# Routing of the first mixture of experts moved into the first attention, one image behind it

## The chip, the core and the metric

One core of one Trainium2 chip runs the whole kernel in one launch. The metric is the device time of an execution in microseconds (us); the runs shown are repeated executions of the same program. A profiled execution adds a trace of every engine: PE (TensorE, with its weight loads PEld), DVE (VectorE), ACT (ScalarE), POOL (GpSimd), SP (SyncE, which issues transfers), and the DMA engines.

## The reference

Eight images of 128 channels and 32x32 positions (1024 tokens) pass four blocks, each added to its input:

```
x = x + attention(channel_norm(x))     # group norm, 8 heads of 16 channels, softmax over 1024 tokens, projection
t = t + moe0(token_norm(t))            # router: softmax of 8 scores, the 2 best experts per token, gates = their probabilities
x = x + linear_attention(channel_norm(x))
t = t + moe1(token_norm(t))
```

In `moe0` expert e computes `h = x w1[e] + b1[e]`, then `silu(h wg[e] + bg[e]) * (h wv[e] + bv[e])`, then `w2[e]` and `b2[e]`. Nothing stands between `w1` and `wg`, `wv`, so the kernel multiplies these once ("folding") and applies one matrix of 128x512 to the tokens.

## The kernel before, in words

The program is a row of stages, each a block with one instruction stream per engine; a barrier of all engines and a clearing of semaphores end each. In order: loading, `normalize_and_project` (queries, keys and values of every image to DRAM), `attention`, `route` (moe0), `experts`, `combine`, `project_qkv`, `convolve`, `attend_and_route` (linear attention with the routing of moe1 inside), `experts` again, `combine_and_store`.

**`attention`.** Softmax takes each row's maximum out of the exponent by three extra rows of the query matrix, so the maxima of image b+1 are computed while image b is attended to. That work is a list of units (`units_of`, with `units_before` for the counts): 128 "max" units (one PE matmul of 128x512, L434, one DVE reduction, L552), two "rows" units (the negated maxima are turned, split in three on POOL, L40 to L48, and sent by SP into the queries), and two "proj" units (six matmuls, L441 and L443; DVE adds the result to X, L568). Each unit uses one of three banks of PSUM in turn: PE fills it (`unit_filled`), DVE empties it (`unit_freed`), and PE waits before unit i until unit i-3 is freed. An image is 32 steps; in a step PE does two pairs of score matmuls (L486), some four units, and the weighing of values by the step before (L466); ACT does two exponentials of 128x1024 (L537). Steps 1, 9, 17 and 25 begin with the end of a quarter: ACT copies the sums (L517), DVE shuffles the denominators (L576), ACT takes their reciprocal (L523, L525), POOL divides (L620). The projection of image b-1 stands in steps 6 and 7 of image b. Image 0 has its maxima ahead, alone; image 7 has no more maxima to compute. Images 1 to 6 are three turns of a loop with two bodies; images 0 and 7 are written out.

**`route`.** For each image, channel-major: PE centres (L785) and averages squares (L793), ACT takes the reciprocal root, DVE multiplies, PE computes 8 scores per token (L811) and turns the tokens (L817), ACT writes the rows with room for gate and number. DVE runs a chain of 22 small dependent operations (softmax, best, second), PE counts how many tokens went to each expert before (45 small matmuls, L802 and L804), DVE makes the places, and POOL sends every 128 rows with one indirect transfer (L1005): 16 per image, 128 in all, each row to its place in DRAM. Once per image one expert is folded: PE turns `w1` (L761), multiplies (L767) and sums the biases (L774) from a source that SP loads (643 KB, two buffers). At the end DVE plans tiles of 256 tokens, and SP writes 15 blocks of blank rows (L1020 seven at fixed places, L1036 eight at places read from a register). POOL and SP wait at the end for all transfers.

**`experts`.** 71 tiles of 256 tokens. Per tile SP reads expert and place from a table and issues two transfers, biases (L1099) and rows (L1100), eight tiles ahead. POOL sends the results, two indirect transfers per tile.

**`attend_and_route`** does the second routing token-major already: tokens are turned, `bn_stats` (L2075) and `bn_aggr` (L2079) give mean and variance, the chain has 14 counted operations (L2114 to L2136), ranks take nine matmuls (L1895, L1897). The first routing after the change has this form, but tokens of one block of 128 are adjacent columns there, and every eighth column here (`chunk`).

Of the kernel before, what the change touches and what calls it, by code (L numbers as in the profile page):

```python
# [12 lines left out]
C = 128  # L13
# [282 lines left out]

STEPS = 32
# [25 lines left out]

def attention(nc, sb, sem, bank, w, X, XF, parts_dram, v_dram):

# [13 lines left out]
    rden = sb("rden", [C, HALF], F32)  # L339
# [7 lines left out]
    held, split_held = sem("held"), sem("split_held")  # L347
    LOADS = 16 * (len(Q_PARTS) + len(K_PARTS))

    def over_images(eng, first, body, last):  # L350
# [13 lines left out]
    def units_at(e, units):  # L364


        if len(units) < STEPS:
            return [(index, unit) for index, unit in enumerate(units) if e == (0 if unit[0] == "rows" else 6)]
        return list(enumerate(units))[e * len(units) // STEPS:(e + 1) * len(units) // STEPS]

    with nc.Block() as block:
        @block.sync
        def _(sp):
# [18 lines left out]

            def first():
# [21 lines left out]
            with sp.Fori(0, B // 2 - 2) as i:  # L415
                body(2 * i + 1, 1, True, True, True)
                body(2 * i + 2, 0, True, True, True)
            body(B - 3, 1, True, True, True)
            body(B - 2, 0, True, True, False)
            body(B - 1, 1, True, False, False)  # L420
            sp.wait_ge(rows_loaded, B * 96)

        @block.tensor
        def _(pe):
# [21 lines left out]

            def first():
                for index, (kind, k) in enumerate(FIRST_UNITS):
# [4 lines left out]
                    else:  # L453
                        rows(0, 0, 5 + index % 3)

# [15 lines left out]
            def body(b, before, par, base, prev, more):  # L471
                units = units_of(prev, more)
                for e in range(STEPS):
                    g, n, s = e // 16, e // 8 % 2, e % 8
                    now = units_at(e, units)
                    for pair in range(2):
# [12 lines left out]
                        for index, (kind, k) in now[:2] if pair == 0 else now[2:]:  # L489
# [4 lines left out]
                            elif kind == "rows":  # L494
                                rows(b if k else b + 1, k, slot)
                            else:
                                project(before, k, slot)
# [14 lines left out]
        def _(act):  # L512
# [6 lines left out]
            def reciprocal(b, q):  # L519
# [3 lines left out]
                act.activation(rden[:], den[:], ACT.Ln).then_inc(den_logged, 1)  # L523
                act.wait_ge(den_logged, b * 4 + q + 1)
                act.activation(rden[:], rden[:], ACT.Exp, scale=-1.0).then_inc(rden_ready, 1)  # L525

            def body(b, before, par, base, prev, more):
                for e in range(STEPS):
# [10 lines left out]
                    if e % 8 == 2 and (prev or e >= 8):  # L539
                        reciprocal(image, q)  # L540

            def last():
                numerators(B - 1, 3)
                reciprocal(B - 1, 3)

            over_images(act, lambda: None, body, last)

        @block.vector
        def _(dve):
# [14 lines left out]
            def add(b, n, slot, filled):  # L564
# [4 lines left out]
                                         op0=ALU.add, op1=ALU.add).then_inc(unit_freed, 1)  # L569

            def sums(b, q):

                dve.wait_ge(o_copied, b * 4 + q + 1)
                dve.wait_ge(den_logged, b * 4 + q)
# [3 lines left out]
            def first():  # L578
                for unit, (kind, k) in enumerate(FIRST_UNITS):
# [5 lines left out]
            def body(b, before, par, base, prev, more):  # L585
                units = units_of(prev, more)
                for e in range(STEPS):
                    for index, (kind, k) in units_at(e, units):
# [3 lines left out]
                        elif kind == "rows":  # L592
                            rows(b if k else b + 1, k, slot, filled)
                        else:
                            add(before, k, slot, filled)
# [3 lines left out]
            def last():  # L599
# [3 lines left out]
                dve.wait_ge(unit_freed, LAST + 2)  # L603
# [4 lines left out]
        def _(pool):  # L608
# [5 lines left out]
            def divide(b, q, used=None):  # L614
# [5 lines left out]
                pool.tensor_tensor(a[:, g, n * HALF:(n + 1) * HALF], o[:], rden[:], ALU.mult).then_inc(a_ready, 1)  # L620

            def first():
                pool.memset(ks[KB:KM, :, :, :], 1.0).then_inc(ones_set, 1)
                split_rows(0, 0, FIRST_UNITS.index(("rows", 0)) + 1)

            def body(b, before, par, base, prev, more):
# [4 lines left out]
                divide(b, 0, base + units.index(("proj", 1)) + 1 if prev else None)  # L631
                if more:
                    row_unit = units.index(("rows", 0))
                    divide(b, 1)
                    split_rows(b + 1, 0, base + row_unit + 1)
                else:
                    divide(b, 1)
                divide(b, 2)

# [1766 lines left out]
```

## Time and profile before

| | us |
|---|---|
| runs, median of 3 | 2379.47 |
| lowest, highest | 2376.33, 2383.52 |
| the profiled execution's own time | 2377.2 |
| its span, first to last instruction | 2375.4 |
| busy in the span: PE, DVE, ACT, POOL | 2007.2, 1442.6, 1130.7, 647.4 |
| mean granted clock of TensorE | 0.89 of 2.4 GHz |

Busy time is a sum over stages with different limits. A stage's limit is read from its own stretch, and from who waits for whom there. Matmul ends are modelled, so a busy PE is not PE at its peak.

### The profile page before, as it was taken

The page shows a single profiled execution, that of the slowest core. Times are in us where ns is not written, and L with a number is a line of the kernel's source. Part 1 is how long each engine was busy: PE and PEld are TensorE (multiplying, and loading weights), DVE is VectorE, ACT ScalarE, POOL GpSimd, SP SyncE. Part 2 cuts the span into 40 slices and gives each one's busy share as a digit, 9 for nine tenths or more (in the row PEclk, how much of TensorE's full clock was granted, in tenths as well). Part 3 has the DMA queues.
Part 4 walks back from the last instruction along what each step waited for, and adds up shares of the span by engine and source line. Part 5 has one row for each costly group of instructions (what it writes and reads, how often), then busy time and mean ns, then how long its engine had stood idle before and what let it go on. Part 6 is the DMA issues. An engine that isn't in the chain of part 4 may idle for free. (4 is left out here: it accounts for less than half of the span.)

```text
span 2375.4 us, 44410 instructions
## 1 busy us (share of the span) xinstructions
PE 2007.2 (85%) x13648; PEld 1113.1 (47%) x13649; DVE 1442.6 (61%) x3119; ACT 1130.7 (48%) x1707; POOL 647.4 (27%) x669
## 2 busy tenths in 40 slices
PE   5739999999999999978737999499667996399994
PEld 2421223222222322225526888356445664399993
DVE  4849888887888888214434666564234666244444
ACT  4630476766766667763214445054214554244443
POOL 0240000000000000015774566100000457455552
PEclk9965899999999999987768999599988996699996
DMA  3464223322223420012223333501201132232326
GB/s 122 177 191 67 45 30 61 56 28 47 28 46 42 59 46 2 1 61 76 86 69 93 106 103 91 194 36 42 70 20 36 51 120 81 84 93 89 89 76 221
DMA packets 113504, 180.17 MB, mean 76 GB/s; under 512 B 23296, under 2 KB 66560, under 8 KB 111040
## 3 DMA queue, kind: packets, MB, share of 16 engines
q1 hardware_dynamic: 94912, 138.22, 23.4%
q0 software_dynamic: 18432, 39.88, 4.9%
q8 instruction: 93, 1.52, 0.3%
q14 instruction: 67, 0.55, 0.1%
HBM read 99.02 MB, written 69.01 MB: 71 GB/s over the span
## 5 line engine op out<-in xcount | busy, mean ns | idle before, releaser
L552 DVE TENSOR_REDUCE mx<-bank 128x1 f32<-128x512 f32 x1024 | 634.1, 683 | 120.7 <-PE bank L434 120.5
L537 ACT ACTIVATE P<-bank 128x1024 f32<-128x1024 f32 x512 | 496.1, 1021 | 323.5 <-PE bank L486 323.1
L434 PE MATMUL bank<-ks,qs 96*128 96x512 bf16 x1024 | 368.9, 412 | 34.6 <-DMA ks<-qk_parts 29.8
L1223 POOL DMA_INDIRECT results<-yo,places x284 | 274.5, 967 | 252.6 <-DVE yo L1213 207.2
L486 PE MATMUL bank<-qs,ks 99*128 99x512 bf16 x1024 | 307.8, 384 | 9.6 <-issue 5.2
L1139 PE MATMUL bank<-xt,up 128*128 128x256 f32 x1136 | 280.7, 391 | 8.8 <-ACT up L1162 1.5
L466 PE MATMUL bank<-P,vt 128*32 128x512 f32 x2048 | 274.5, 608 | 0.7 <-ACT P L537 0.7
L2231 POOL DMA_INDIRECT dispatched<-planes,places x128 | 124.4, 972 | 424.7 <-DVE stats L2075 361.9
L1139 PEld LDWEIGHTS bank<-xt,up 128*128 128x128 f32 x1136 | 207.8, 193 | 45.3 <-issue 18.8
L434 PEld LDWEIGHTS bank<-ks,qs 96*128 96x128 bf16 x1024 | 100.2, 98 | 271.7 <-DVE mx L552 158.9
L486 PEld LDWEIGHTS bank<-qs,ks 99*128 99x128 bf16 x1024 | 77.3, 97 | 291.3 <-ACT P L537 204.1
L620 POOL TENSOR_TENSOR a<-o,rden 128x512 f32<-128x512 f32 x32 | 40.6, 1268 | 599.3 <-ACT rden L525 436.3
L1170 ACT ACTIVATE hidden<-bank,rec 128x256 f32<-128x256 f32 x284 | 125.4, 474 | 143.3 <-PE bank L1139 143.2
L1005 POOL DMA_INDIRECT dispatched<-rows,places x128 | 125.4, 979 | 65.8 <-issue 40.4
L1148 PE MATMUL bank<-planes,hidden 128*128 x1136 | 138.5, 275 | 0.7 <-DVE y L1208 0.7
L1148 PEld LDWEIGHTS bank<-planes,hidden 128*128 128x128 f32 x1136 | 132.5, 192 | 1.0 <-issue 0.9
L1208 DVE TENSOR_TENSOR y<-bank,rec 128x256 f32<-128x256 f32 x142 | 60.3, 425 | 104.9 <-PE bank L1148 104.9
L1122 PE MATMUL bank<-weights,xr 128*128 128x128 f32 x284 | 55.3, 277 | 79.8 <-DMA xr<-dispatched 79.8
L1659 PE MATMUL bank<-planes,bands 32*32 32x240 f32 (+2 forms) x3840 | 84.7, 395 | 39.2 <-issue 22.6
L1175 ACT ACTIVATE gate<-bank,rec 128x256 f32<-128x256 f32 x142 | 67.4, 474 | 101.5 <-PE bank L1139 101.5
L1202 DVE SCALAR_TENSOR_TENSOR hidden<-bank,rec,gate 128x256 f32<-128x256 f32 x142 | 68.7, 484 | 60.0 <-ACT gate L1175 49.6
L1680 DVE STREAM_TRANSPOSE planes<-out 128x1024 f32<-128x1024 f32 x24 | 43.7, 1886 | 94.8 <-ACT out L1672 94.8
(285 smaller groups left out, 2619.9 us busy)
## 6 DMA issues: line engine op xcount, KB each, us to landing
xr<-dispatched SPq DMA_DIRECT2D x142, 130.0 KB, 2.2
y<-results SPq DMA_DIRECT2D x64, 256.0 KB, 4.8
qk_parts<-parts SPq DMA_DIRECT2D x16, 768.0 KB, 4.9
qs<-qk_parts SPq DMA_DIRECT2D x96, 128.0 KB, 6.0
ks<-qk_parts SPq DMA_DIRECT2D x96, 128.0 KB, 6.6
v_turned<-vt SPq DMA_DIRECT2D x8, 1024.0 KB, 3.9
vt<-v_turned SPq DMA_DIRECT2D x8, 1024.0 KB
src<-e_to_fold SPq DMA_DIRECT2D x8, 643.0 KB, 3.9
```

Of the source, the lines that this page charges most:

```text
L434: pe.matmul(bank[:, slot, :], qs[0:KB, par, h, c * C:(c + 1) * C], ks[0:KB, par, h, half * HALF:(half + 1) * HALF], start=True, stop=True) ...
L466: ins = pe.matmul(bank[32 * j:32 * j + 32, 4, :], vt[:, par, s, head * VH:(head + 1) * VH], P[:, (2 * e + j // 2) % SLOTS, j % 2 * HALF:(j ...
L486: ins = pe.matmul(bank[:, 2 * pair + u, :], ks[:, par, head, s * C:(s + 1) * C], qs[:, par, head, n * HALF:(n + 1) * HALF], start=True, st ...
L537: act.activation(P[:, x % SLOTS, :], bank[:, 2 * pair:2 * pair + 2, :] .rearrange("p a t -> p (a t)"), ACT.Exp).then_inc(probs_ready, 1)
L552: dve.tensor_reduce(mx[:, k // 2, k % 2:k % 2 + 1], bank[:, slot, :], AX.X, ALU.max).then_inc(unit_freed, 1)
L1005: pool.indirect_dma_start(xd_dram, bass.IndirectOffsetOnAxis(places[:, p, q, c:c + 1], 0), rows[:, p, q, c, :], None).then_inc(sent[p], 16)
L1139: ins = pe.matmul(bank[:, 2 + f, 0:SLOT], up[:, p, f * C:(f + 1) * C], xt[:, p, :], start=True, stop=True)
L1148: ins = pe.matmul(bank[:, 6 + p, q * C:(q + 1) * C], hidden[:, p, f, q * C:(q + 1) * C], weights(e, W2 + f * C), start=(f == 0), stop=(f = ...
L1170: act.activation(hidden[:, p, f, :], bank[:, 2 + f, 0:SLOT], ACT.Gelu, bias=rec[:, r, f:f + 1]).then_inc(h_ready, 1)
L1223: pool.indirect_dma_start(yd_dram, bass.IndirectOffsetOnAxis(places[:, p, q:q + 1], 0), yo[:, p, q, :], None).then_inc(sent[p], 16)
L1659: ins = pe.matmul(sums[:, :, y0:y1], bands[rows, m * TAPS + dy, :], plane[:, :, y0 + dy - PAD:y1 + dy - PAD], start=(dy == DY_ORDER[0]), s ...
L2231: pool.indirect_dma_start(xd_dram, bass.IndirectOffsetOnAxis(places[:, p, q, k:k + 1], 0), rows[p][:, q, k, :], None).then_inc(sent[p], 16)
```

## The change

`attention` and `route` (for moe0) become one function, `attend_and_route_first`. While image b is attended to, image b-1 is routed: four units join the list, DVE's and POOL's small operations stand at fixed steps, and POOL sends the 16 blocks of rows at the end of its work for the image. Image 7 is routed behind the last step. POOL, not ACT, normalises the rows; POOL, not DVE, makes the places. The loop over images is written out. Folding moves into the maxima of image 0: POOL loads the source (one buffer, in the space of the exponentials), ACT copies, and the products go to DRAM; SP loads them back at the end of image 7 into the space of the normalised input, with the other expert matrices. Blank rows get one buffer of four blocks, filled four times. `experts` loads the biases with two transfers per tile.

```diff
+    if prev:
+        ...
+        at = 44 if more else 3
+        units[at:at] = [("turn", 0), ("turn", 1), ("logits", 0)]
+        at = 94 if more else 6
+        units[at:at] = [("ranks", 0)]
...
-        with eng.Fori(0, B // 2 - 1) as i:
-            body(2 * i + 1, 2 * i, 1, units_before(2 * i + 1), True, True)
-            body(2 * i + 2, 2 * i + 1, 0, units_before(2 * i + 2), True, True)
+        for b in range(1, B - 1):
+            body(b, b - 1, b % 2, units_before(b), True, True)
...
```

SP, behind the last image:

```diff
+            sp.wait_ge(unit_filled, LAST)
+            for e in range(E):
+                sp.dma_start(wres[:, e, 0:4 * C], folded[e, :, 0:4 * C]).then_inc(resident_loaded, 16)
...
+            for part in range(4):
+                sp.wait_ge(blank_ready, 2 * part + 2)
+                for u in range(E // 2):
...
+                        sp.dma_start(blank_rows_at(sp, n), blank[:, u]).then_inc(blanks_sent, 16)
...
```

PE, in the maxima of image 0, and two of its new units:

```diff
+                    if index % 16 == 6:
+                        turn_w1(index // 16)
+                    elif index % 16 == 9:
+                        multiply(index // 16)
+                    elif index % 16 == 10:
+                        sum_bias(index // 16)
+                pe.wait_ge(product_copied, 2 * E)
...
+            def turn(b, n, slot):
+                pe.wait_ge(X_added, 2 * b + 2)
+                for u in range(4):
+                    ins = pe.transpose(bank[:, slot, u * C:(u + 1) * C], chunk(b, 4 * n + u), w["ident"])
...
+            def ranks(b, slot):
+                pe.wait_ge(mask_ready, b + 1)
+                pe.matmul(bank[:, slot, 0:(G + 1) * E], w.before, flat(mask), start=True, stop=False)
+                for d in range(1, G + 1):
...
```

PE, behind the last step:

```diff
+                for n in range(2):
+                    turn(B - 1, n, n)
+                logits(B - 1, 2)
+                ranks(B - 1, 3)
...
```

ACT, in an image and in the maxima of image 0:

```diff
+                    if prev and e == 13:
+                        rstds(before)
+                    if prev and e == 18:
+                        exponentials(before)
...
+            def first():
+                for e in range(E):
+                    act.wait_ge(w1_turned, e + 1)
+                    act.activation(w1t, bank[:, 0, 0:2 * C], ACT.Copy).then_inc(w1_copied, 1)
...
+                act.wait_ge(fold_stored, 16 * E)
...
```

DVE:

```diff
+            def moments(b, n, slot, filled):
...
+                for u in range(4):
+                    dve.bn_stats(stats[:, 4 * n + u, :], bank[:, slot, u * C:(u + 1) * C]).then_inc(stats_part, 1)
+                dve.tensor_copy(outgoing[:, 4 * n:4 * n + 4, 0, 0:C], bank[:, slot, :].rearrange("t (q c) -> t q c", q=4)).then_inc(unit_freed, 1)
...
+            def set_places(b):
+                dve.wait_ge(located, (b + 1) * RANK)
+                dve.wait_ge(sent, b * SENDS)
+                dve.tensor_copy(places[:], place[:]).then_inc(placed, 1)
...
+                    if prev and e == 16:
+                        weigh_experts(chain(before, 0), before, base + units.index(("logits", 0)) + 1)
+                    if prev and e == 17:
+                        choose_best(chain(before, 4), before)
+                    if prev and e == 19:
+                        choose_second(chain(before, 8), before)
+                    if prev and e == 26:
+                        set_places(before)
...
```

POOL: normalising, the folding in the maxima of image 0, the end, and the order in an image:

```diff
+            def normalize(b):
+                pool.wait_ge(rstd_ready, b + 1)
+                pool.tensor_tensor(per["ms"][:], mv[:, :, 0], per["rs"][:], ALU.mult).then_inc(normed, 1)
...
+                        pool.tensor_scalar(outgoing[:, q, k, 0:C], outgoing[:, q, 0, 0:C], per["rs"][:, q:q + 1], per["ms"][:, q:q + 1],
+                                           ALU.mult, ALU.subtract).then_inc(normed, 1)
...
+            def first():
+                pool.memset(ks[KB:KM, :, :, :], 1.0).then_inc(ones_set, 1)
+                pool.wait_ge(ones_set, 1)
+                for e in range(E):
+                    if e:
+                        pool.wait_ge(fold_ready, e)
+                    pool.dma_start(source, to_fold[e]).then_inc(source_loaded, 16)
+                    if e:
+                        pool.dma_start(folded[e - 1], product).then_inc(fold_stored, 16)
+                    if e == 4:
+                        split_rows(0, 0, FIRST_UNITS.index(("rows", 0)) + 1)
+                    pool.wait_ge(product_copied, 2 * e + 2)
...
+            def last():
+                divide(B - 1, 3)
+                normalize(B - 1)
+                finish_rows(B - 1)
+                locate(B - 1, LAST + 6)
+                send(B - 1)
+                pool.wait_ge(unit_filled, LAST + 2)
+                for part in range(4):
+                    pool.wait_ge(blanks_sent, 16 * part * E // 2)
+                    pool.memset(blank, 0.0).then_inc(blank_ready, 1)
...
+                split_rows(b, 1, base + units.index(("rows", 1)) + 1)
+                if prev:
+                    divide(before, 3)
+                divide(b, 0, base + units.index(("proj", 1)) + 1 if prev else None)
+                if prev:
+                    normalize(before)
+                divide(b, 1)
+                if more:
+                    split_rows(b + 1, 0, base + units.index(("rows", 0)) + 1)
+                if prev:
+                    finish_rows(before)
+                    locate(before, base + units.index(("ranks", 0)) + 1)
+                divide(b, 2)
+                if prev:
+                    send(before)
...
```

SP in `experts`:

```diff
-                sp.dma_start(rec[:, r, :], bres[:, bass.ds(e, 1), :].rearrange("c o n -> c (o n)")).then_inc(loaded[r], 16)
+                sp.dma_start(rec[:, r, 0:4], biases[:, bass.ds(e, 1), :].rearrange("c o n -> c (o n)")).then_inc(loaded[r], 16)
+                sp.dma_start(rec[:, r, 4:], down_biases[:, bass.ds(e, 1), :].rearrange("c o n -> c (o n)")).then_inc(loaded[r], 16)
```

Not shown: `logits` (eight matmuls, tokens as weights), the chains' operations (4, 6 and 8 on DVE), `finish_rows` (2 on POOL) and `locate` (10 on POOL, each behind the one before), the plan of tiles (as before), and a division that writes the reciprocal over the denominators, for which DVE's shuffle now waits for POOL's last division.

## Rows read from the trace of the kernel before

**Rows 1.** Stretches: window, length, busy PE, PEld, DVE, ACT, POOL, clock, DMA share, GB/s.

```profile
179.00:255.00 76.00, 75.55 (x129) 13.38 (x128) 75.50 (x128) 0.00 (x0) 1.39 (x4) 0.50 0.58 85
353.00:451.00 98.00, 97.37 (x514) 28.97 (x511) 81.96 (x139) 67.37 (x76) 7.80 (x12) 1.00 0.31 44
...
1054.00:1254.00 200.00, 127.88 (x784) 88.12 (x784) 82.42 (x303) 47.45 (x74) 128.94 (x130) 0.70 0.27 87
```

**Rows 2.** Timeline, image 1: start, us, engine, line, operation, count [idle before <- releaser].

```profile
367.30 2.48 DVE L552 TENSOR_REDUCE mx<-bank 128x1 f32<-128x512 f32 x4 [0.44 <-PE bank L434]
```

**Rows 3.** Timeline of ACT: the copies that end a quarter, images 1 to 3.

```profile
431.08 0.60 ACT L517 ACTIVATE o<-bank 128x512 f32<-128x512 f32 x1 [0.53 <-PE bank L466]
...
455.34 0.60 ACT L517 ACTIVATE o<-bank 128x512 f32<-128x512 f32 x1 [0.63 <-PE bank L466]
...
531.51 0.60 ACT L517 ACTIVATE o<-bank 128x512 f32<-128x512 f32 x1 [0.53 <-PE bank L466]
...
560.61 0.60 ACT L517 ACTIVATE o<-bank 128x512 f32<-128x512 f32 x1 [1.68 <-PE bank L466]
```

**Rows 4.** Timelines of DVE and PE, maxima of image 0 and folding; one transfer of POOL.

```profile
243.90 12.64 DVE L552 TENSOR_REDUCE mx<-bank 128x1 f32<-128x512 f32 x21
...
1208.28 3.78 PE L767 MATMUL bank<-src,w1t 128*128 128x512 f32 x4 [0.58 <-DVE w1t L896]
...
1193.41 1.95 PE L774 MATMUL bank<-src 128*128 128x1 f32 x16 [2.30 <-DVE wres L900]
...
out<-done POOLq DMA_DIRECT2D x8, 512.0 KB, 6.0
```

**Rows 5.** Timelines of PE and DVE in the second routing.

```profile
1980.10 1.14 PE L1879 MATMUL bank<-weights,X 128*128 128x128 f32 x8
...
1957.68 1.68 DVE L2075 BATCH_NORM_STATS2 stats<-bank 128x6 f32<-128x128 f32 x8
1959.28 0.62 DVE L2079 BATCH_NORM_AGGREGATE mv<-stats 128x2 f32<-128x6 f32 x8
...
1961.30 3.94 PE L1887 MATMUL bank<-router,X 128*128 128x8 f32 x16 [0.93 <-ACT kT L1943]
...
1970.28 0.22 DVE L2120 TENSOR_REDUCE lmax<-logits 128x8 f32<-128x64 f32 x1
...
1972.90 0.23 DVE L2133 TENSOR_TENSOR second<-key,k 128x64 f32<-128x64 f32 x1
```

**Rows 6.** POOL: a send, the last division, and two lines' durations (min/median/max ns).

```profile
1248.02 0.96 POOL L1005 DMA_INDIRECT dispatched<-rows,places  x1 [0.31 <-issue]
...
1043.81 1.26 POOL L620 TENSOR_TENSOR a<-o,rden 128x512 f32<-128x512 f32 x1 [13.05 <-ACT rden L525]
...
L42 POOL TENSOR_TENSOR nm_rest<-nmT,nm_parts x16: 416/417/418, 220.6 to 965.2; 32x128 f32<-32x128 f32 x16
...
L620 POOL TENSOR_TENSOR a<-o,rden x32: 1261/1268/1273, 289.8 to 1043.8; 128x512 f32<-128x512 f32 x32
```

**Rows 7.** Timelines around the routing stage's two ends; the page's landing of blank rows.

```profile
1052.44 0.75 DVE L568 SCALAR_TENSOR_TENSOR X<-bank,weights,X 128x512 f32<-128x512 f32 x1 [1.82 <-PE bank L443]
...
1054.23 3.35 POOL L995 MEMSET blank<- 128x3900 f32 x1 [9.15 <-POOLq L2261]
...
1057.90 3.48 SPq L1020 DMA_DIRECT2D dispatched<-blank  x7
...
1219.59 8.07 SPq L1036 DMA_DIRECT2D dispatched<-blank  x8
...
dispatched<-blank SPq DMA_DIRECT2D x15, 130.0 KB, 2.1
...
1254.02 0.60 SPq L1099 DMA_DIRECT2D rec<-bres  x1
```

**Rows 8.** Timeline of SP in the first experts, one tile apart.

```profile
1401.45 0.49 SPq L1099 DMA_DIRECT2D rec<-bres  x1
...
1404.63 0.50 SPq L1099 DMA_DIRECT2D rec<-bres  x1
```

More of the change, by code:

```diff
@@ new lines, in attend_and_route_first @@
+    small = {n: sb(n, [C, G, E], F32) for n in
+             ("raw", "logits", "shifted", "e", "key", "without", "eq2", "best", "second", "slot", "at")}
+    four, two = sb("four", [C, G, 4], F32), sb("two", [C, G, 2], F32)
+    ranked = sb("ranked", [C, G + 1, E], F32)
+    per = {n: sb(n, [C, G], F32) for n in ("rs", "ms", "lmax", "k1", "l2", "k2", "e2", "esum")}
+    mask = sb("mask", [C, G + 1, E], BF16)
+    base, tiles, ends, pad = (sb(n, [C, E], F32) for n in ("base", "tiles", "ends", "pad"))
@@ L367, in units_at @@
         if len(units) < STEPS:
-            return [(index, unit) for index, unit in enumerate(units) if e == (0 if unit[0] == "rows" else 6)]
+            at = {"rows": 0, "proj": 6, "turn": 9, "logits": 9, "ranks": 22}
+            return [(index, unit) for index, unit in enumerate(units) if e == at[unit[0]]]
         return list(enumerate(units))[e * len(units) // STEPS:(e + 1) * len(units) // STEPS]
@@ new lines, in choose_second @@
+            def choose_second(then, b):
+                s, v = small, per
+                then(dve.tensor_tensor(s["eq2"][:], s["without"][:], wide(v["l2"]), ALU.is_equal))
+                then(dve.tensor_tensor(flat(s["eq2"]), flat(s["eq2"]), w["firstness"], ALU.mult))
+                then(dve.tensor_reduce(v["k2"][:], s["eq2"][:], AX.X, ALU.max))
+                then(dve.tensor_tensor(s["second"][:], s["eq2"][:], wide(v["k2"]), ALU.is_equal))
+                dve.tensor_tensor(mask[:, 0:G, :], s["best"][:], s["second"][:], ALU.add).then_inc(mask_ready, 1)
+                dve.wait_ge(exp_ready, b + 1)
+                then(dve.tensor_reduce(v["esum"][:], s["e"][:], AX.X, ALU.add))
+                dve.reciprocal(outgoing[:, :, 0, C:C + 1], v["esum"][:].unsqueeze(2)).then_inc(chosen, 1)
@@ new lines, in locate, with then @@
+            def locate(b, ranked_count):
+                done = [b * RANK]
+                s = small
+                def then(ins):
+                    ins.then_inc(located, 1)
+                    done[0] += 1
+                    pool.wait_ge(located, done[0])
+                pool.wait_ge(unit_freed, ranked_count)
+                then(pool.tensor_tensor(s["slot"][:], ranked[:, 0:G, :], base[:].unsqueeze(1).to_broadcast([C, G, E]), ALU.add))
+                then(pool.tensor_tensor(base[:], base[:], ranked[:, G, :], ALU.add))
+                if b:
+                    pool.wait_ge(placed, b)
+                for k, hot in enumerate(("best", "second")):
+                    then(pool.tensor_tensor(s["at"][:], s["slot"][:], s[hot][:], ALU.mult))
+                    over_experts(then, place[:, :, k:k + 1], s["at"], ALU.add)
@@ L622, in first, with send @@
+            def send(b):
+                pool.wait_ge(row_ends, 2 * b + 2)
+                pool.wait_ge(normed, 17 * b + 17)
+                pool.wait_ge(placed, b + 1)
+                pool.sem_inc(dma_held, 1)
+                for q in range(G):
+                    for k in range(2):
+                        pool.indirect_dma_start(xd_dram, bass.IndirectOffsetOnAxis(places[:, q, k:k + 1], 0),
+                                                outgoing[:, q, k, :], None).then_inc(sent, 16)
             def first():
@@ L1061, in experts @@
     sent = [sem("sent0"), sem("sent1")]
-    LOADS = 16 * 2
+    LOADS = 16 * 3
     def over_tiles(eng, turn, first, finish):
```

620 lines of the change are left out of this document (253 added, 367 removed).

## The prediction

> **What bounds the kernel now.** I read the table of stretches first, to give every stage its length and its limit. Three stretches matter [rows 1]: the maxima of image 0 (76 us), one image of the first attention (98 us), and the first routing, a stage of its own between attention and experts (200 us). In the routing no engine is full: PE 128 of 200 us, POOL 129. The timeline of POOL says what that is: 128 indirect sends, one each 0.96 + 0.31 = 1.27 us [rows 6], so 162 us, and the stage ends with them. In attention PE reads 97 of 98 us and DVE 82 [rows 1], but the timeline shows a ring: per step of four maxima DVE works 2.48 us and then waits 0.44 us for PE [rows 2], and PE in turn waits for a bank that DVE frees. A step is thus 2.92 us, and DVE work put into a step costs only what exceeds 0.44 us, while PE work costs nearly all of itself. In the maxima of image 0 DVE alone sets the pace, 21 maxima in 12.64 us, 0.60 each [rows 4], with TensorE's granted clock at 0.50 [rows 1], its 1.2 GHz level.
>
> **The change, part by part**, as microseconds against the profiled execution (2377.2, span 2375.4; 2.3 under the median of the three runs).
>
> *Routing stage gone, a tail put in its place.* Removed: 1054.0 to the first issue of the experts at 1254.0 [rows 1, 7]. What comes instead, on the clock of before: POOL ends the division of quarter 2 of image 7 at 1030.8 (1043.81 less 13.05 idle, [rows 6]). Now the 16 sends of image 6 stand there, 16 x 1.27 = 20.2 us, so the last division runs at 1051.0 and not 1043.8: 7.2 us late. The last addition to X ended at 1053.2 [rows 7], hence 1060.4. Then: two turned blocks 0.7 (eight transposes take 1.14 [rows 5], half of that exposed, and latency), eight bn_stats 1.7 and eight aggregations 0.6 [rows 5], two copies of 128x512 estimated at 0.65 each (a maximum of that size takes 0.60 [rows 4]), 0.7 for two tiny activations (estimate): 1065.4. On DVE 15 small dependent operations to the mask at 0.26 each (2.62 us for ten steps of the same chain in the second routing [rows 5]) make 3.9, ranks and their copy 1: 1070.3. POOL meanwhile normalises: 17 operations of 128 columns, for which the nearest row is 0.42 us (32x128, [rows 6]), 7.1 us: 1072.6; two more, then ten to locate, at the same 0.42: 1077.6; the places 0.3; 16 sends 20.2: 1098. Then the blank rows, four rounds that share one buffer: a memset of 1,040 columns (0.9, from 3.35 for 3,900 [rows 7]), a copy and gaps (0.45, estimate), the issues (3.48 for seven fixed, 8.07 for eight with a register [rows 7]) and the landing (2.1 by the median of [rows 7]): 4 x 1.35 + 11.5 + 4 x 2.1 = 25.3, to 1123.4. The stage end takes 2.7 (1254.02 less the last send's end at 1248.98 [rows 6, 7], less some 2.3 of landing): 1126. So -128 us. POOL's unknown prices set the ends: 0.24 each gives -133, 1.0 gives -111. The 32 loads of the expert matrices on SP (under 0.5 us of issue each, as the blanks) wait for PE's last unit of image 7 and then run beside its last ten steps: nothing; without that cover 15 us.
>
> *Images 1 to 6 carry the routing.* Steps 10 and 11 get two turned blocks and the logits. PE adds 1.14 for the transposes and between 1.95 (sixteen instructions that load 128x128 and stream one column [rows 4]) and 3.94 (the second routing's logits, from tokens that lie apart [rows 5]); here tokens are adjacent, so I take 1.95. DVE adds 1.7 + 1.3 + 0.6 + 0.2. Followed through the ring of three banks, this delays the loop by some 3.5 us, since PE's logits wait for the first copy and the next maxima for the second. The chain of choices adds 4, 6 and 8 operations of 0.26 to steps 16, 17 and 19: less the 0.44 of slack that is 0.6, 1.5 (the slack of step 17 is used by the shuffle already) and 1.6. Ranks and places 0.3. Sum 7.5 an image, 45 in all. Lower end: DVE's work all hidden, 3.5 of PE alone, 21; upper: nothing hidden, 12.2, 73. ACT adds under 1.3 us of tiny activations to 98 us of which it uses 67 [rows 1]: hidden. POOL adds 12 us of arithmetic and 20 of sends to 8 busy: the sends start at step 26 and end one step into the next image, before the division that waits behind them there; if they took twice as long the projection would wait.
>
> *Image 7* has no maxima; PE's additions show nearly in full: +4 (3 to 6).
>
> *Loops unrolled.* From quarter to quarter an image takes 24.3 us (431.08 to 455.34) and over a turn of the loop 29.1 (531.51 to 560.61) [rows 3]. Two turns go: -9.7. Images 0 to 2 run straight from code to code already, and no wait for code shows there, so I add none; one of 2 us an image would cost 10.
>
> *Folding during the maxima of image 0.* PE adds per expert two transposes, a product (3.78 us at 1.2 GHz, half of that at 2.4, [rows 4]) and the biases (1.95 at 2.4 GHz). DVE has three banks filled and one more unit between: 4 x 0.60 = 2.4 us of cover. Which level? The stretch stands at 0.50 with PE in steady but thin use; the fold makes it dense. I take the product at the low level and the biases at the high: 3.8 + 0.4 + 1.95 - 2.4 = 3.75, times 8 is 30. The first source is issued by POOL after its memset, into a queue of transfers still busy: 5. The last product is stored before the first exponential may write the same buffer: 3. Sum +38. Lower end, high level throughout: 1.65 x 8 = 13. Upper end: biases at the low level too, 5.7 x 8 = 46, plus those 8, plus the single source buffer: POOL's load of 643 KB, by the 6.0 us of a 512 KB transfer issued by POOL [rows 4], just about fits the twelve maxima (7.2 us) between two experts; 2 us late each time is 16. That is 70.
>
> *Experts.* SP issues a third transfer per tile, 0.5 us. A tile takes 3.18 us (1401.45 to 1404.63, [rows 8]) and SP runs eight tiles ahead, so even a loss of 0.14 us a tile would not use up the lead: only the first tile is later, 0.7 in each layer, +1.4 (0 to 9).
>
> Sum: -128 + 45 + 4 - 9.7 + 38 + 1.4 = -49, so 2328 for the profiled execution and **2330** as a median.
>
> A rule against the change: in the routing of before, DVE's small operations keep their 0.22 us beside POOL's sends, and the chain of the second routing its 0.26 [rows 5]. That says nothing of POOL arithmetic beside DVE. By the Trainium skill ("SBUF — State Buffer", Who interferes with whom) a DVE operation with two SBUF inputs and a GpSimd operation that reads SBUF lock each other out for the whole instruction. No row of before tests it for such pairs.
>
> **The rivals.**
> (a) *Lock-out of DVE and POOL.* If the two exclude each other, some ten choices in the tail each wait for one normalising operation (10 x 0.42 = 4 us), and in six images the division (1.27 [rows 6]) stops the chain once: 8. Then 2342. Against it: the 32 divisions ran beside DVE's maxima and shuffles at 1.261 to 1.273 [rows 6].
> (b) *Folding bound.* The clock stays at 1.2 GHz and the sources come late: +70 there, 2362. For it: 0.50 for all of the stretch; against: attention, with dense PE work, stands at 1.00 [rows 1].
> (c) *All hidden in the slack*: +13 and +21, 2281. For it 0.44 us idle in each of 32 steps; against, the chain is bunched in three of them.
> (d) *It does not hide the sends*: POOL, in order, is still sending when image b's projection needs a division. At 5 us in six images 2360. Against: 20 us fit in the seven steps from 26 to 33.
> (e) *Slower*: POOL's small operations are dear. They cost 29 p in the tail, and in an image DVE stops at step 26 for places that ten of them produce, starting at step 22.5, 10.7 us earlier: over p = 1.07 us every image halts. From p = 1.4 the gain is gone (29 x 1.0 + 6 x 3.3 = 49); at 1.6 it is 2396. For it: no row has POOL operations with broadcast or per-token factors, and the only row for such shapes is 0.42 [rows 6]; against: 512 columns cost 1.27.
>
> **How the numbers follow.** Forecast 0.40, (a) 0.12, (b) 0.20, (c) 0.11, (d) 0.05, (e) 0.12. A measurement of this kernel tells some 0.3% from no change, 7 us. Of (b), 0.08 lies with dearer images inside that band. So faster 0.80, same 0.08, slower 0.12. The range 2285 to 2375 leaves out (e) and the far ends of (b) and (c).
>
> **What would show it.** The first exponential of image 0 some 38 us later; a granted clock between 0.5 and 1 in the maxima; 107.9 us between the same quarters of two images, where 100.4 stood (431.08 to 531.51, [rows 3]); no long step between images 2 and 3 or 4 and 5; last addition to first expert load some 66 us; POOL's small operations near 0.42. Wrong would be: a maximum waiting for a source, DVE waiting for places at step 26, or a POOL operation over 1 us.

## The result, and the profile after

The changed kernel takes 2361.4 us (median of ten runs, 2358.4 to 2366.2) against 2380.7 for the kernel before on the same chip: a ratio of 0.992, with a 95% interval of 0.991 to 0.993. It is faster by 19 us (0.8%), where the forecast was 49. The profiled execution took 2360.2 us, with a span of 2358.0 against 2375.4, so the two spans differ by 17.4. That is what the table splits, by marks that stand in both timelines (the copies that end a quarter, the first issue of the experts, the end of the span).

| Term | forecast | measured |
|---|---|---|
| folding in the maxima of image 0 (to the first copy that ends a quarter, 283.18, then 337.35) | +38 | +54.2 |
| images 1 to 6, loops unrolled | +45 - 9.7 | +32.4 |
| image 7 | +4 | +3.0 |
| last such copy to the first issue of the experts | -128 | -120.7 |
| experts and all behind them | +1.4 | +13.7 |
| sum | -49.3 | -17.4 |

Two terms, folding and experts, hold 28.5 of the 31.9 us that are missing; the tail holds 7.3, and the images give 3.9 back.

**The maxima of image 0** answer to [rows 1], first group. The table of stretches of the kernel after, in pieces of 14 us (columns as there):

```profile
179.00:193.00 14.00, 3.80 (x7) 0.71 (x7) 4.28 (x7) 0.00 (x0) 0.00 (x0) 0.50 1.05 164
...
221.00:235.00 14.00, 13.44 (x40) 5.27 (x39) 10.09 (x18) 1.33 (x4) 1.31 (x3) 0.62 0.23 67
...
263.00:277.00 14.00, 11.46 (x38) 5.07 (x38) 9.41 (x16) 1.16 (x3) 1.29 (x3) 0.74 1.07 140
277.00:291.00 14.00, 5.10 (x9) 2.23 (x10) 2.32 (x4) 0.39 (x1) 0.00 (x0) 0.50 0.64 165
```

In the first and the last of these PE is busy for 3.80 and 5.10 of 14 us only, and in both the DMA engines are busy (share 1.05, and 1.07 running into 0.64). Between them PE is full (13.44 of 14) at a granted clock of 0.62: a mean over stretches at its two levels, 0.50 while it multiplies and 1.00 while it sums the biases, as the windows of these two pieces show:

```profile
208.62:212.24 3.62, 3.62 (x6) 1.37 (x5) 1.33 (x3) 0.00 (x0) 0.00 (x0) 0.50 0.00 0
212.44:214.28 1.84, 1.84 (x18) 1.80 (x17) 0.69 (x1) 0.43 (x1) 0.00 (x0) 1.00 0.00 0
```

The timelines say what ends each wait, PE first, then POOL's additions (one an expert):

```profile
179.16 3.80 PE L522 MATMUL bank<-ks,qs 96*128 96x512 bf16 x7 [15.99 <-DMA ks<-qk_parts]
193.19 0.69 PE L538 MATMUL bank<-weights,P 128*128 128x128 f32 x2 [10.23 <-DMA P<-e_to_fold]
```

```profile
214.58 0.20 POOL L986 TENSOR_TENSOR P<-P 128x4 f32<-128x4 f32 x1 [12.05 <-ACT P L704]
...
228.24 0.20 POOL L986 TENSOR_TENSOR P<-P 128x4 f32<-128x4 f32 x1 [12.06 <-ACT P L704]
...
253.84 0.20 POOL L986 TENSOR_TENSOR P<-P 128x4 f32<-128x4 f32 x1 [4.73 <-ACT P L704]
...
270.19 0.20 POOL L986 TENSOR_TENSOR P<-P 128x4 f32<-128x4 f32 x1 [14.74 <-ACT P L704]
...
293.36 0.20 POOL L986 TENSOR_TENSOR P<-P 128x4 f32<-128x4 f32 x1 [21.58 <-ACT P L704]
```

The steady period is 13.66 us (214.58 to 228.24), where sixteen maxima took 9.63 (12.64 for 21, [rows 4]): 4.03 an expert, 32.2 for eight. The first source cost a wait of 10.2, and the sixth and seventh period are 16.35 and 23.17 long, 12.2 too much together. 32.2 + 10.2 + 12.2 = 54.6, the whole term to 0.4 us. The last store, costed at 3, shows no cost: the first exponential waited for PE's scores.

```profile
310.38 1.02 ACT L687 ACTIVATE P<-bank 128x1024 f32<-128x1024 f32 x1 [3.59 <-PE bank L626]
```

What fills the DMA engines in the long periods is on SP's timeline: twelve transfers of 128 KB for image 1 begin at 251.43.

```profile
251.43 0.70 SPq L447 DMA_DIRECT2D qs<-qk_parts  x1
```

Inside a steady period DVE stands still twice, 2.68 us behind the product and 1.23 behind the sums of biases (in brackets in the two DVE rows):

```profile
208.62 3.62 PE L547 MATMUL bank<-P 128*128 128x512 f32 x4
...
212.44 1.84 PE L554 MATMUL bank<-P 128*128 128x1 f32 x16
212.64 0.69 DVE L731 TENSOR_REDUCE mx<-bank 128x1 f32<-128x512 f32 x1 [2.68 <-PE bank L522]
...
214.56 9.06 DVE L731 TENSOR_REDUCE mx<-bank 128x1 f32<-128x512 f32 x15 [1.23 <-PE bank L522]
```

**The images.** The same quarters of two images are 107.06 us apart (below; 100.43 before, [rows 3]), with PE at 103.13 of them. No step between two images is 5 us longer any more. The 6.63 us that an image grew by are spread unevenly over its quarters, which take 26.06, 27.44, 24.62 and 28.94 us now and took 24.00, 23.82, 24.26 and 28.35 (image 1): 2.1 in the quarter with the turned blocks and the logits, 3.6 in the one with the choices, 0.4 and 0.6 in the other two.

```profile
437.83 0.60 ACT L667 ACTIVATE o<-bank 128x512 f32<-128x512 f32 x1 [0.47 <-PE bank L606]
463.89 0.60 ACT L667 ACTIVATE o<-bank 128x512 f32<-128x512 f32 x1 [0.47 <-PE bank L606]
491.33 0.60 ACT L667 ACTIVATE o<-bank 128x512 f32<-128x512 f32 x1 [0.47 <-PE bank L606]
515.95 0.60 ACT L667 ACTIVATE o<-bank 128x512 f32<-128x512 f32 x1 [0.40 <-PE bank L606]
544.89 0.60 ACT L667 ACTIVATE o<-bank 128x512 f32<-128x512 f32 x1 [0.47 <-PE bank L606]
```

**The tail** answers to [rows 6, 7]. POOL's timeline behind the last division:

```profile
1156.08 0.20 POOL L925 TENSOR_TENSOR ms<-mv,rs 128x8 f32<-128x8 f32 x1 [14.14 <-ACT rs L711]
1156.39 12.53 POOL L931 TENSOR_SCALAR outgoing<-outgoing,rs,ms 128x128 f32<-128x128 f32 x16
...
1169.52 0.32 POOL L956 TENSOR_TENSOR slot<-ranked,base 128x64 f32<-128x64 f32 x1
...
1173.88 1.06 POOL L971 DMA_INDIRECT dispatched<-outgoing,places  x1 [1.16 <-DVE places L821]
1178.08 0.98 POOL L971 DMA_INDIRECT dispatched<-outgoing,places  x1 [3.14 <-issue]
...
1196.73 0.98 POOL L999 MEMSET a<- 128x1040 f32 x1
...
1214.40 0.96 POOL L999 MEMSET a<- 128x1040 f32 x1 [5.90 <-DMA dispatched<-a]
```

POOL is idle for 14.14 us, then needs 12.53 for the sixteen normalised blocks, 0.78 each; the ten small steps to the places take 0.20 to 0.32 each; the second send starts 3.14 us after the first has ended; the blank rows take from 1196.73 to the experts' first issue at 1222.90, 26.2.

**The experts** answer to [rows 8]. The loads of one tile (number 30 of 71, counted from 0) and the next on SP's timeline of the kernel after, and PE's transposition of that tile:

```profile
1322.28 0.50 SPq L1105 DMA_DIRECT2D rec<-biases  x1
1322.93 0.49 SPq L1106 DMA_DIRECT2D rec<-XF  x1
1323.63 0.43 SPq L1107 DMA_DIRECT2D xr<-dispatched  x1
1325.62 0.50 SPq L1105 DMA_DIRECT2D rec<-biases  x1
```

```profile
1326.53 0.38 PE L1129 MATMUL bank<-weights,xr 128*128 128x128 f32 x2
```

The tokens of tile 30 are asked for 2.9 us before PE turns them. In the kernel before the same two rows were 14.8 us apart:

```profile
1341.46 0.45 SPq L1100 DMA_DIRECT2D xr<-dispatched  x1
...
1356.22 0.38 PE L1122 MATMUL bank<-weights,xr 128*128 128x128 f32 x2
```

SP has lost most of its lead. The first experts (first transposition to last addition of y) last 238.7 us instead of 232.2, 6.5 of the term's 13.7; their start gives 0.6, and the remaining 6.6 lie in the stages behind. In the second experts, where a tile takes 3.73 us, SP's loop with three transfers is the shorter one: there its lead grows to 16.5 us as before (17.2), and the stage is 0.5 us longer.

### The profile page after: what moved, and what is told of

It is laid out like the page before. It is cut to its first block and busy times, and to the rows that moved or that the text cites. A ratio compares the mean times of both kernels' runs of the same rounds, so it can differ in the third digit from the quotient of the medians.

```text
span 2358.0 us, 41266 instructions
## 1 busy us (share of the span) xinstructions
PE 1932.0 (82%) x13306; PEld 1080.4 (46%) x13307; DVE 1437.8 (61%) x3128; ACT 1100.1 (47%) x1690; POOL 783.2 (33%) x931
## 5 line engine op out<-in xcount | busy, mean ns | idle before, releaser
L522 PE MATMUL bank<-ks,qs 96*128 96x512 bf16 x1024 | 357.9, 403 | 46.5 <-DVE mx L731 30.5
L921 POOL TENSOR_TENSOR a<-o,den 128x512 f32<-128x512 f32 x32 | 40.5, 1266 | 372.3 <-ACT den L675 352.9
L971 POOL DMA_INDIRECT dispatched<-outgoing,places x128 | 123.7, 966 | 41.7 <-issue 39.0
L931 POOL TENSOR_SCALAR outgoing<-outgoing,rs,ms 128x128 f32<-128x128 f32 x128 | 100.5, 794 | 0.9
```

The source lines that it names most:

```text
L522: pe.matmul(bank[:, slot, :], qs[0:KB, par, h, c * C:(c + 1) * C], ks[0:KB, par, h, half * HALF:(half + 1) * HALF], start=True, stop=True) ...
L931: pool.tensor_scalar(outgoing[:, q, k, 0:C], outgoing[:, q, 0, 0:C], per["rs"][:, q:q + 1], per["ms"][:, q:q + 1], ALU.mult, ALU.subtract) ...
L971: pool.indirect_dma_start(xd_dram, bass.IndirectOffsetOnAxis(places[:, q, k:k + 1], 0), outgoing[:, q, k, :], None).then_inc(sent, 16)
```

## The experiments

Each starts from the kernel after and is timed against the kernel before on the same chip; e4 contains e3, e7 contains e4, and e9 is all of them but e2. The edits are shown in their main lines. The kernel after itself stands at 0.992 and 2361.4 us.

**One tile of biases (e1).**

```diff
-  sp.dma_start(rec[:, r, 0:4], biases[:, bass.ds(e, 1), :]...).then_inc(loaded[r], 16)
-  sp.dma_start(rec[:, r, 4:], down_biases[:, bass.ds(e, 1), :]...).then_inc(loaded[r], 16)
+  sp.dma_start(rec[:, r, :], bres[:, bass.ds(e, 1), :]...).then_inc(loaded[r], 16)
```

> Both kinds of biases lie in one tile again (in the dead end of XF, loaded after the last projection), so that SP issues two transfers a tile in both experts' stages and not three; nothing else. The theory: with three, SP needs 3.28 us a tile (it idles a constant 1.50 us between a tile's last issue and the next tile's first, which is what its register loads take), more than the 3.18 of the tile itself, and so sets the pace of the first experts; with two the time from the first transposition to the last addition of y goes back from 238.7 to about 232 us, SP's idle time before a tile from 1.50 to about 2.2, and the total falls by 7, to 2354 (0.989 of the kernel before). The rival: the first experts are slower because their matrices and biases now lie in XF or because of the state in which the new tail leaves the chip; then 238.7 stays and the total is 2361 (0.992).

2351.5 us, 0.9876 (0.9855 to 0.9898). The first experts last 233.1 us, and tile 30 is asked for 15.0 us ahead again:

```profile
1312.14 0.44 SPq L1108 DMA_DIRECT2D xr<-dispatched  x1
```

```profile
1327.14 0.38 PE L1130 MATMUL bank<-weights,xr 128*128 128x128 f32 x2
```

The rival falls: the matrices lie in XF here too. The 5.6 us of the trace are the third transfer; that the median fell by 10 and not by 7 lies within its interval (5 us either way). That the stages behind are not back (568.9 us from the last y to the second experts' first transposition, 565.0 before, 570.0 after) is not explained by it.

**Image 1's stacks late (e2).**

```diff
   max_rows(0, 0, 0)
+  sp.wait_ge(source_loaded, 16 * E)
   load_qk(1, 1, 0)
```

> SP loads the first half of image 1's query and key stacks (12 transfers of 128 KB) only when the last source of the folding has landed, and not in the middle of the folding; nothing else. The theory: these transfers fill the DMA engines from 251 to 280 us and make the sixth and seventh source late, which costs 2.7 + 9.5 = 12 us of the 54 that the maxima of image 0 grew by; without them all periods are the steady 13.7 us and the first exponential comes 12 us earlier: total 2349 (0.987). The rival: the sources' lateness only moves, since the late stacks then hold up the maxima of image 1, or the periods are long for another reason (PE full at a low clock): within 3 us of 2361.

2359.4 us, 0.9919 (0.9901 to 0.9938): nothing. Yet the first half of the theory holds. POOL's last addition comes at 294.98 instead of 306.88, 11.9 us earlier, with no long period left. Then the gain is handed back at one row on ACT:

```profile
309.73 1.94 ACT L688 ACTIVATE P<-bank 128x1024 f32<-128x1024 f32 x2 [14.83 <-DMA folded<-P]
```

The last folded matrix must be stored before the first exponential may use its buffer, and the store, issued at 295.48, now shares the DMA engines with the late stacks. So the stacks cost 12 us where they were, and as much where they went.

**Two sources (e3).**

```diff
-  source, ... = spare(W1_COLS + WGV_COLS + BIAS_COLS), ...
+  source, ... = [spare(W1_COLS + WGV_COLS + BIAS_COLS) for p in range(2)], ...
```

> Two source buffers instead of one, so that the matrices of expert e+1 are asked for while expert e is folded; the stacks of image 1 are loaded where they were. The theory: with 13.7 us of lead a source that takes 10 to 16 us beside SP's transfers costs at most 2 us instead of 12: total 2350 (0.987), and the steady period stays 13.7, since it is set by the pieces that the folding puts between PE's maxima and not by the source. The rival: the single buffer sets the steady period as well (a source is asked for only after the product's last addition, lands 6 us later and is turned at once); then the period falls by up to 4 us an expert, and the total by up to 12 + 28 = 40, to 2321.

2348.8 us, 0.9868 (0.9849 to 0.9887), within 2 us of the theory. The steady period is 12.1 to 13.5 us (additions at 204.54, 216.67, 229.55, 242.81, 256.26), 0.7 us less on average: the single buffer set little of it. The granted clock of the first periods reads higher, though, 0.74 where it read 0.62:

```profile
207.00:221.00 14.00, 12.81 (x43) 5.03 (x42) 11.63 (x21) 1.15 (x3) 1.31 (x3) 0.74 0.33 103
```

**And the pieces cut in two (e4).**

```diff
-  elif index % 16 == 9:
-      multiply(index // 16)
-  elif index % 16 == 10:
-      sum_bias(index // 16)
+  elif index % 16 in (9, 11):
+      multiply(index // 16, (index % 16 // 11,))
+  elif index % 16 in (13, 15):
+      sum_bias(index // 16, (0, 1) if index % 16 == 13 else (2, 3))
```

> As the two source buffers, and the product and the sums of biases are each cut in two, with one or two maxima between the pieces (units 9, 11, 13, 15 of 16 instead of 9 and 10). First theory: the folding costs 4 us an expert because its pieces (3.62 and 1.84 us on PE) are longer than the three filled banks that DVE has before it, so that DVE idles 2.68 and 1.23 us; pieces of 1.8 and 0.9 us fit, and at least 2.5 us of the 4 go: 20 below the two buffers alone, 2330 (0.979). Second theory: PE is full at a granted clock of 0.62, and sixteen maxima with a folding are 13.3 us of PE however they are cut: 0 to 4 below the two buffers alone.

2339.0 us, 0.9827 (0.9806 to 0.9848), 10 below e3, between the two theories. The trace is of the fastest of its five executions, 2332.2 us. Three periods are 10.2 to 10.6 us, as the first had it; later ones, with less time between two sources, wait for them again (258.83 to 277.67, 18.8). The second theory took the clock as given, and it is not: with the pieces cut it reads 0.83 and 0.88 where it read 0.62 in the kernel after and 0.74 in e3.

```profile
207.00:221.00 14.00, 13.12 (x52) 6.21 (x51) 12.07 (x20) 1.75 (x4) 1.31 (x3) 0.83 0.22 66
221.00:235.00 14.00, 12.35 (x57) 6.43 (x56) 13.38 (x24) 1.33 (x4) 2.59 (x6) 0.88 0.24 67
```

How much of the 10 us is the cut itself and how much the clock that came with it, these runs do not tell apart: no trace has the cut pieces at e3's clock.

**And the transfers paced (e7).** POOL also issues the first source ahead of its memset.

```diff
   load_qk(0, 0, 0)
+  sp.wait_ge(source_loaded[0], 16)
   load_qk(0, 0, 1)
   load_v(0, 0)
+  load_qk(1, 1, 0, (0, 1, 2))   # each pair of transfers behind one more source
   max_rows(0, 0, 0)
-  load_qk(1, 1, 0)
+  load_qk(1, 1, 0, (3, 4, 5))
```

> As the two source buffers with the pieces cut in two, and the transfers paced: the first source is asked for ahead of POOL's memset, SP loads the second half of image 0's stacks and its values only when that source has landed, and image 1's stacks two transfers at a time, behind the third to the eighth source. The theory: what is left of the folding beside its steady 10.5 us an expert is two stretches in which PE waits for a source, 10 us at the first and some 17 at the last two; paced, both go, the first exponential comes near 267 us instead of 287, and the total is 20 below the cut pieces alone: 2319 (0.974). The rival: as with the late stacks alone, the wait only moves (to the second half of image 0, to the first maxima of image 1, or to the last store): less than 5 below 2339.

2322.4 us, 0.9755 (0.9734 to 0.9777), 17 below e4. The periods are 10.2 to 10.4 us up to the seventh expert's addition, and the first exponential comes at 271.37, where it was 310.38 after and 256.37 before: the folding costs 15 us instead of 54. Three edits stand in it (the first source ahead of the memset, the second half of image 0's stacks behind it, image 1's stacks in pairs), and what each is worth was not tried.

```profile
245.60 0.20 POOL L998 TENSOR_TENSOR P<-P 128x4 f32<-128x4 f32 x1 [8.69 <-ACT P L713]
...
255.87 0.20 POOL L998 TENSOR_TENSOR P<-P 128x4 f32<-128x4 f32 x1 [8.67 <-ACT P L713]
...
267.81 0.20 POOL L998 TENSOR_TENSOR P<-P 128x4 f32<-128x4 f32 x1 [10.90 <-ACT P L713]
```

**ACT normalises image 7 (e5).**

```diff
+  for k in (1, 0):
+      for q in range(G):
+          act.activation(outgoing[:, q, k, 0:C], bank[:, q // 4, q % 4 * C:(q % 4 + 1) * C], ACT.Identity,
+                         bias=per["ms"][:, q:q + 1], scale=per["rs"][:, q:q + 1]).then_inc(normed, 1)
```

> For image 7 alone, ACT writes the sixteen normalised blocks from PSUM (with one DVE operation for the negated shift), and POOL, which needs 12.5 us for them between the standard deviations (1156.0) and the first send (1173.9), goes straight on to places. The theory: POOL's sixteen operations of 0.785 us, which the sum had at 0.42, stand on the path to the sends; without them ten steps to locate (3.2 us) follow the ranks (about 1160.6), so the first send comes at 1165 and the total falls by 9, to 2352 (0.988). The rival: the sends would wait anyway for the choices and the ranks on DVE; then it falls by less than 3.

2354.2 us, 0.9895 (0.9873 to 0.9917). The first send starts at 1164.83 instead of 1173.88, as forecast to 0.2 us; the total falls by 7.

```profile
1156.16 2.90 ACT L727 ACTIVATE outgoing<-bank,ms,rs 128x128 f32<-128x128 f32 x8 [0.29 <-DVE ms L884]
```

```profile
1164.83 1.05 POOL L981 DMA_INDIRECT dispatched<-outgoing,places  x1 [1.15 <-DVE places L828]
1169.02 0.98 POOL L981 DMA_INDIRECT dispatched<-outgoing,places  x1 [3.14 <-issue]
```

The gap between the first two sends stays.

**Blank rows early (e6).**

```diff
-  blank = a[:]...[:, 0:E // 2 * SQ * ROW]...     # four rounds behind the last send
+  blank = room[0][:, 0:BLANKS * SQ * ROW]...     # all fifteen, in the dead probabilities
   divide(B - 1, 3)
+  pool.wait_ge(pv_done, B * STEPS)
+  pool.memset(blank, 0.0).then_inc(blank_ready, 1)
```

> All fifteen blank tiles get places of their own in the dead probabilities and are filled in POOL's idle 14 us ahead of the normalising; seven go out then, eight behind the plan, beside the last sends, instead of in four rounds behind them. The theory: the four rounds are 26 us of the tail (1196.7 to 1222.9), as the sum had them (25.3), and what stays is the landing of the last send: the experts start 23 us earlier, total 2338 (0.982). The rival: the eight tiles with an address from a register need the plan, and their transfers slow the sends beside them: 10 to 15 us only.

2341.3 us, 0.984 (0.982 to 0.9859). The experts' first issue moves from 1222.90 to 1201.02, 21.9 us, of which 20.7 lie behind the last copy that ends a quarter; from the second on, the sends beside the eight late tiles keep their 0.30 between them.

**Choices spread (e8).** The ranks' unit and ACT's exponentials for the routing follow one and two steps later.

```diff
-  if prev and e == 16:
-      weigh_experts(...)
-  if prev and e == 17:
-      choose_best(...)
-  if prev and e == 19:
-      choose_second(...)
+  AT = {14: (0, 1), 15: (2, 3), 16: (4, 5), 17: (6,), 18: (7, 8), 19: (9, 10), 20: (11, 12), 21: (13,), 23: (14, 15)}
```

> In images 1 to 6 the sixteen operations of the choice of experts are spread over steps 14 to 23, one to three a step, instead of 4, 5 and 7 in steps 16, 17 and 19; each waits for the one before it only when its own step comes, and the ranks follow at step 23 instead of 22. The theory: a step has 0.44 us in which DVE waits for PE, so the three bunches cost 3.7 of the 6.6 us that an image grew by, and spread out they cost about 1: 2.6 an image, 16 in all, total 2346 (0.985), the same quarters of two images 104.5 us apart instead of 107.1. The rival: the 6.6 are PE's transposes, logits and ranks and the long operations on two turned blocks at steps 10 and 11, or waits between the engines; then within 4 of 2361.

2344.1 us, 0.985 (0.9829 to 0.9872). The same quarters are 104.33 us apart (441.44 to 545.77), 2.7 less; six images make 16.4 of the 17. All of it comes off the quarter with the choices, 27.44 to 24.71 us, and the other three keep their lengths. In the kernel after the last seven of the choices stand between two groups of maxima (first fence, 475.29 to 476.82); spread out, two operations take the place of the 0.44 us and the next maxima do not wait (second fence):

```profile
472.29 3.08 DVE L731 TENSOR_REDUCE mx<-bank 128x1 f32<-128x512 f32 x5 [0.44 <-PE bank L522]
475.29 0.22 DVE L800 TENSOR_TENSOR eq<-without,l 128x64 f32<-128x64 f32 x1
...
476.82 2.43 DVE L731 TENSOR_REDUCE mx<-bank 128x1 f32<-128x512 f32 x4
```

```profile
471.20 2.48 DVE L731 TENSOR_REDUCE mx<-bank 128x1 f32<-128x512 f32 x4
473.60 0.21 DVE L837 SCALAR_TENSOR_TENSOR without<-best,shifted 128x64 f32<-128x64 f32 x1
473.85 0.22 DVE L839 TENSOR_REDUCE l<-without 128x8 f32<-128x64 f32 x1
474.13 3.08 DVE L731 TENSOR_REDUCE mx<-bank 128x1 f32<-128x512 f32 x5
```

**All together (e9)**: the edits of e1 and of e5 to e8, with those of e3 and e4 that e7 holds.

> All the parts that paid, in one kernel: two source buffers with the pieces cut and the transfers paced, one tile of biases, the blank tiles early, ACT's normalising of image 7, and the choices spread over ten steps. If the five terms lie one behind the other, their gains add up: 39 for the folding, 10 for the biases, 7 for the normalising, 20 for the blank tiles and 17 for the choices make 93 below 2361, so 2268 (0.953 of the kernel before). The rival: the terms overlap, above all the two of the tail (sends that start 9 us earlier meet the blank tiles' transfers) and the folding with the stacks; then at least a quarter of the sum is missing: above 2290.

2267.6 us, 0.9516 (0.9499 to 0.9533), where the sum gave 2268. That it meets the sum to 1 us is luck, since each of the five gains is known to some 5 us; but a quarter of the sum is not missing, so the terms stand one behind the other. This kernel is 4.8% under the kernel before, where the change alone gave 0.8%.

## Why the size was wrong, point by point

*Folding, +38: the step that failed.* The steady part was right, 30 forecast and 32.2 measured, with the product at 3.62 us and a granted clock of 0.50 and the biases at 1.84 and 1.00, as it took them. That choice of levels was partly luck: it called PE's use of the stretch before "thin", and [rows 1] has PE busy for 75.55 of 76 us there. What failed is the sentence that POOL's load "by the 6.0 us of a 512 KB transfer" just about fits between two experts. The price itself was not too low: where SP's transfers leave the engines free, a source lands in 4.6 to 5.0 us (e3, e4, e7). But the forecast put the wait for a late source at nothing, took lateness into the upper bound only, and so left 12.2 us out. Yet [rows 1] showed a DMA share of 0.58 in that very stretch, and SP's timeline of before has the twelve transfers for image 1 from 224 us on, in the middle of the maxima. With a cover of some 7 us, a source that takes 9 to 17 us beside them (from issue to PE's use: 16.6, 9.1 and 15.2 for the first, sixth and seventh) stops PE. The first source, costed at 5, cost 10.2 for the same reason. "A maximum waiting for a source" was the forecast's own sign of being wrong. e2 and e7 show it: take the stacks out of the way and the long periods go, but of what was tried only the paced version (e7) kept them from holding up something else. Rival (b) named late sources and a clock that stays at 0.50; the sources came late, the clock did not stay, and its +70 was above the 54 as the forecast's +38 was below.

*Experts, +1.4: the other step that failed.* "SP runs eight tiles ahead" was read off the ring's eight buffers and not off the timeline. SP was 14.8 us ahead in the kernel before, a lead that it gains in the first eighteen tiles (2.2 us at the first) because its own loop is shorter than a tile. With three transfers its loop (0.65 + 0.69 + 0.44 of issue and 1.50 between tiles, 3.28) is longer than the 3.18 of a tile. The 5.7 us of lead that it has at the third tile, where the first two tiles take 4.8 each, are down to 3 by the thirtieth, and from there SP sets the pace. e1 gives 5.6 us back. The 6.6 us in the stages behind stay open: from the last y to the second experts 565.0 us before, and 567.4 to 572.5 in the kernel after and all nine experiments, whatever their edit. 1.8 of the 6.6 lie in the convolution (121.7 us from its first to its last matmul before, 123.4 after, 126.2 in e3) and 2.2 in the second routing (167.8 us between its first and last logits, then 170.0), neither of which had its arithmetic changed. The kernel before has one trace only, and the ten others differ by 5 us among themselves, so how much of the 6.6 the change causes is not known.

*The tail, -128.* Right to 7 us, and the difference has its rows: 12.5 us of normalising instead of 7.1, because 0.42 us from a 32x128 operation stood for one of 128 columns with two factors per token, which takes 0.78; 3.1 us between the first two sends, where the trace of before has 1.97 at the same place, a row that the forecast did not read. The locating steps were cheaper (0.20 to 0.32, not 0.42), and the last division ran 7.2 us late behind the sends of image 6, as forecast. The mean price of POOL's 29 operations, 0.54, lies between the bounds of 0.24 and 1.0. e5 and e6 confirm the chain: what is taken from either part comes off the end.

*Images, +45 - 9.7.* Right as a sum: 107.06 us, forecast as 107.9, and no turn of a loop is left. Of its parts one was right: the bunched choices were put at 3.7 us an image, their quarter grew by 3.6, and spreading them (e8) leaves 0.9 of that. The turned blocks and logits were put at 3.5 and cost 2.1; the other two quarters grew by 1.0 together, where ranks and places were put at 0.3. That these two errors nearly cancel is luck.

*Rivals.* (a) is not borne out: in the tail DVE's choices ran beside POOL's normalising (1156.39 to 1168.92), with two inputs from SBUF, at the price that they have in e5, where POOL does nothing beside them (0.22 us each); of POOL's sixteen operations the first two took 0.84 and 0.85 us, the others 0.79.

```profile
1157.70 0.23 DVE L792 TENSOR_TENSOR best<-key,k 128x64 f32<-128x64 f32 x1
1157.96 0.22 DVE L794 SCALAR_TENSOR_TENSOR without<-best,shifted 128x64 f32<-128x64 f32 x1
```

That is against the rule of the Trainium skill ("SBUF — State Buffer", Who interferes with whom) for this pair. (c) is out by the 6.6 us an image, (d) because the sends were over before the division behind them could start (for image 0, sent by 519.54 us and the division at 522.59, which had waited 1.3 us for ACT), (e) by the 0.20 to 0.32 us of the small steps, though its fear was right for the normalising.

## What to carry to other kernels

A transfer that is asked for in a stretch must be priced with what else is on the DMA engines in that stretch, and moving the other transfers can leave their wait to turn up at the next store (e2); paced, it went (e7). The number of buffers in a ring is not a lead: read the lead from the timeline, as issue to use of the same tile, and compare the issuing engine's loop with the consumer's period. Extra work on an engine that waits a little in every step is free only in portions of that wait, so spread it.

## What the hardware showed unexpectedly

With two long pieces of PE work cut in two, the granted clock over a period read 0.83 to 0.84 (e4, e7), where it read 0.72 to 0.74 in e3 and 0.62 to 0.63 in the kernel after. A POOL operation of 128 columns with two factors per token took 0.78 us, nearly twice a plain one of the same width on 32 partitions. Between the first and the second send of image 7 lie 3.1 to 3.5 us in the kernel after and in all nine experiments, where the sends of the images before go on after 0.3. What fills it was not tried. DVE's plan of tiles runs beside it (2.93 of the 3.10 us); but in the kernel before the same plan only stretched three sends from 0.96 to between 1.16 and 1.35 us, and the 1.97 us there came with DVE idle.
